# Six buffers and earlier loads for the expert results between two layers, and twelve key copies moved to GpSimd's queue

## The chip, the cores and the metric

One Trainium2 chip. The program runs on 8 cores, each with its own TensorE (matrix products, called PE in the rows), VectorE (DVE), ScalarE (ACT), GpSimd (POOL) and SyncE (SP, which here only issues transfers). The metric is the device time in microseconds of the slowest core; less is better. The cores don't talk to each other.

## The reference

A transformer block with three sublayers, in float32, on x of 2 sequences x 1024 tokens x 512:

```
x = x + 0.5 * ffn(layernorm(x))
x = x + attn(layernorm(x))
x = x + 0.5 * ffn(layernorm(x))

ffn:  8 experts, the two best of softmax(h @ router.T) per token, weights made to sum to 1
      y_e = (silu(h @ gate_e.T) * (h @ up_e.T)) @ down_e.T          (352 hidden)
      out = sum over the two chosen of weight * y_e
attn: 16 heads of 32, softmax(q k^T / sqrt(32)) v over 1024 keys, then @ w_out.T + b_out
```

## The kernel before

Each core owns 256 queries of one sequence. Keys and values need all 1024 tokens of it, so a core computes the first ffn for all 1024 (eight tiles of 128 tokens), attention for its 256, and the second ffn for its 256 (two tiles). Matrix products are made of three passes with operands split in a high and a low part: ScalarE writes the high part (`gu_hi`, `hT_hi`, `kT_hi`, `outT_hi`), VectorE subtracts it and writes the low part (`gu_lo` and so on). The names `gu_hi` and `gu_lo` also hold the split attention weights, and parts of results.

There is no scheduler: each engine has its own program, written out in order, and semaphores tie them. The order between the layers stands in lists: `key_order` for TensorE, `ACT_PARTS` and `ACT_BETWEEN` for ScalarE, `DVE_PARTS` (L223) for VectorE. SyncE and GpSimd issue transfers in the order of their code; each works off one queue, and a wait holds all that is behind it.

The stretch that matters lies between the first ffn and the attention, some 165 to 262 us of the profiled execution:

- The results of the experts 0 to 6 go, weighted later, to `y_rows` in HBM, two rows for each token. A **pair** is the two rows of each token of one tile, 128 x 2 x 512 floats, 512 KB. `load_pairs` (L651) loads a pair; `combine` (L1585) adds both halves to `x_sb`, two VectorE instructions a pair (L1589, L1591), and raises `pairs_added`. There are two buffers, `pair[:, t % 2]`, so pair t is loaded when pair t - 2 is combined. The pairs 6 and 7 are issued by SyncE behind `stack_queries(0)` (L763).
- The results of expert 7, the last, don't go through HBM. `mark_own` builds 0/1 matrices `is_row`, `own_low` (L1631 in the rows) splits the results, `own_rows` (L2241) on TensorE brings them to their tokens, and `add_own` (L1636) adds them to `x_sb`.
- When a couple of tiles is complete, VectorE makes the variance (`var`: L1274 and on), ScalarE the root, VectorE the reciprocal (`rstd`: L1285 to L1291), ScalarE the normalized tile; TensorE transposes it (`hT2`), and it is split into `hT_hi`, `hT_lo`. The unit `V split` splits the value weights, `K split` the key weights; `Q`, `K` and `V` units are products with them, `max` units the block maxima of the scores.
- The scores need keys and queries stacked. `stack_head` (L600 in the rows) copies 32 rows of one head of a group three times (high, low, high part) into `kst`, 64 KB each; a half of a group's keys is four heads, 12 copies. `stack_keys` issues them from SyncE, but for the fourth head of group 0's second half (`BY_POOL`), which GpSimd issues (L911). `stack_queries` does the same for the queries. The sixteen rows of `kst` from 96 on hold two marks for each of the eight key blocks; these key rows are written once (L906, GpSimd) and spread over all heads by one transfer (L766).

```
            wait_gu_split(sp, K_ITEM)
            sp.wait_ge(key_rows_ready, 1)
            sp.dma_start(rows_of[:, 1:, :], rows_of[:, 0:1, :].to_broadcast([2 * TT, 2 * HG - 1, TOK])).then_inc(key_rows_in, 16)

            stack_keys(0, 0)
            stack_queries(1)
            stack_keys(0, 1)
            stack_keys(1, 0)
            load_gu(O_ITEM)
            stack_keys(1, 1)
```

The first `max` unit of a group waits on TensorE for all twelve copies of the group's first half.

Of the kernel before, what the change touches and what calls it, by code (L numbers as in the profile page):

```python
# [36 lines left out]
P = 128  # L37
BANK = 512
# [3 lines left out]
CHOSEN = 2  # L42
# [71 lines left out]
def macaron_block(nc, x, w_gu, w_dn, w_router, w_attn, b_out, consts, key_blocks, h_rows, y_rows, out):  # L114
# [93 lines left out]
    def value_units(*ts):  # L208
# [15 lines left out]
        [("own", 0), ("own", 1), ("var", 0), ("rstd", 0), ("pair", 2), ("pair", 3)] + tiles(0, 1),  # L224
        [("own", 2), ("own", 3), ("var", 1), ("Q", 0), ("rstd", 1), ("K split",), ("own", 4), ("own", 5)] + tiles(2, 3),
        [("pair", 4), ("V split",), ("K", 0, 0), ("pair", 5), ("var", 2), ("Q", 1), ("rstd", 2), ("pair", 6), ("pair", 7)] + tiles(4, 5),
# [27 lines left out]
    with ExitStack() as ctx:  # L254
# [109 lines left out]
        with ExitStack() as att:  # L364
# [6 lines left out]
            qst = sb(att, "qst", [P, HEADS, QUERIES], F32R)  # L371
            kst = sb(att, "kst", [P, 2, HG, TOK], F32R)
# [32 lines left out]
        pair_in, pairs_added = [sem(f"pair_in{n}") for n in range(2)], sem("pairs_added")  # L405
# [218 lines left out]

        def h_tile(m, t):
            return h_sb[:, t, :] if t < 4 else h_more[:, t - 4, :]
# [4 lines left out]
        def _(sp):  # L631
# [19 lines left out]
            def load_pairs(m):  # L651

                for slot in range(2):
                    scattered = [n for b, n in blocks.uses.items() if blocks.slot[b] == slot and b[0] == m and b not in blocks.kept]
                    sp.wait_ge(y_out[slot], 16 * max(scattered))
                if m == 0:
                    for n in range(2):
                        sp.wait_ge(short_out[n], 16 * len(range(n, OWN, 2)))
                    sp.wait_ge(filled, 16 * 3)
                tiles = y_rows.rearrange("(c t p) d -> t p c d", c=CHOSEN, p=P)  # L660
                for t in range(TILES[m] - (PER if m == 0 else 0)):
                    n = (0, TT)[m] + t
                    if n >= 2:

                        sp.wait_ge(pairs_added, n - 1)
                    sp.dma_start(pair[:, t % 2, :, :], tiles[t]).then_inc(pair_in[t % 2], 16)
                    if m == 0 and t == 3:
                        load_gu(V_ITEM)
# [92 lines left out]
            for t in range(TT - PER, TT):  # L761
                sp.wait_ge(pairs_added, t - 1)
                sp.dma_start(pair[:, t % 2, :, :], y_rows.rearrange("(c t p) d -> t p c d", c=CHOSEN, p=P)[t]).then_inc(pair_in[t % 2], 16)  # L763
            wait_gu_split(sp, K_ITEM)
            sp.wait_ge(key_rows_ready, 1)
# [5 lines left out]
            stack_keys(1, 0)  # L771
# [32 lines left out]
        def _(pool):  # L804
# [104 lines left out]
            pool.wait_ge(key_rows_ready, 1)  # L909
            wait_drained(pool, ("K", 0, HALVES - 1))  # L910
# [20 lines left out]
        def _(act):  # L931
# [224 lines left out]
            def unit(u):  # L1156
                if u[0] == "hT2":
                    hi(u, hT_hi[:, :, u[1] * P:(u[1] + 1) * P], unit_bank(u).rearrange("p (c q) -> p c q", c=KC))
# [71 lines left out]
        def _(dve):  # L1230
# [334 lines left out]
            def wide_finish(i, before):  # L1565
# [12 lines left out]
                if e == OWN:  # L1578
                    mark_own(2)
                    for b in blocks.plain[0][i - 2:i + 1]:  # L1580
                        own_low(b)
                    for t in range(PER):
                        combine(0, t)

            def combine(m, t):  # L1585

                n = (0, TT)[m] + t
                dve.wait_ge(pair_in[t % 2], 16 * (n // 2 + 1))
                link(v.scalar_tensor_tensor(out=x_sb[:, t, :], in0=pair[:, t % 2, 0, :], scalar=pair_weight[:, t, 0:1],  # L1589
                                            in1=x_sb[:, t, :], op0=ALU.mult, op1=ALU.add))  # L1590
                v.scalar_tensor_tensor(out=x_sb[:, t, :], in0=pair[:, t % 2, 1, :], scalar=pair_weight[:, t, 1:2],  # L1591
# [170 lines left out]
            def own_unit(u):  # L1762
# [3 lines left out]
                elif u[0] == "pair":  # L1766
                    if u[1] in (PER * 2, PER * 2 + 1):

                        dve.wait_ge(x_added, u[1] + 1)
                    combine(0, u[1])  # L1770
                elif u[0] == "var":
                    dve.wait_ge(x_added, (u[1] + 1) * PER)
# [600 lines left out]
```

## Time and profile before

| what | value |
|---|---|
| runs of the kernel before | 461.53, 463.8, 495.76 us (median 463.8) |
| profiled execution, its own time | 462.03 us |
| its span, slowest core (core 5) | 460.2 us; the cores span 449.5 to 460.2 us |
| TensorE busy | 410.9 us, 89% of the span |
| VectorE busy | 312.6 us, 68% |
| ScalarE busy | 213.8 us, 46% |
| GpSimd busy | 110.8 us, 24% |
| chain that ended last, by engine | PE 60%, DVE 16%, DMA 9%, issue 5%, SPq 5% |

Busy shares are means over stages with different limits. The chain goes back from the last instruction, at each step to what released it; "SPq" in it is time in which SyncE's queue was issuing, "issue" time in which an engine waited for nothing that the profile shows. Times inside the profile count from the start of the span of the slowest core.

### The profile page before, as it was taken

The numbers are of one execution on the slowest core, as the hardware profiler recorded it, in microseconds if no ns is written. First come the engines' busy times: TensorE is split into PE (matmuls) and PEld (weight loads), VectorE is DVE, ScalarE is ACT, GpSimd is POOL, SyncE is SP. The second block draws the span as 40 slices with busy tenths as digits, with TensorE's granted clock in tenths as the row PEclk, the third lists the DMA queues.
The fourth block names the chain that finished last, engine by engine and source line by source line (L and its number), as shares of the span: only waits on it lengthen the run. The fifth ranks groups of instructions, "written<-read, shape, count | busy, mean of one in ns | idle before, by whom it ended". The sixth has DMA issues, their size and how long they took to land.

```text
span 460.2 us, 7991 instructions; the slowest of 8 cores (449.5 to 460.2 us)
## 1 busy us (share of the span) xinstructions
PE 410.9 (89%) x2931; PEld 320.7 (70%) x2931; DVE 312.6 (68%) x726; ACT 213.8 (46%) x350; POOL 110.8 (24%) x124
## 2 busy tenths in 40 slices
PE   3887999999999889999898799998988977799995
PEld 3576988988998778587676566665554666677862
DVE  3976557755753737999745377698998764567545
ACT  1734355655553636324421735437566143365730
POOL 0005043344336220000001024152345302033100
PEclk9897999999999989999999899999989999799999
DMA  7983345765765542536613722133860787489222
GB/s 211 339 219 100 131 140 208 255 188 174 240 216 175 206 147 95 180 117 155 115 47 99 173 62 62 44 70 80 255 194 1 204 264 204 49 259 281 88 65 96
DMA packets 23157, 71.43 MB, mean 155 GB/s; under 512 B 4879, under 2 KB 7439, under 8 KB 20546
## 3 DMA queue, kind: packets, MB, share of 16 engines
q1 hardware_dynamic: 18898, 59.11, 43.4%
q0 software_dynamic: 4208, 11.67, 9.3%
q8 instruction: 28, 0.46, 0.4%
q14 instruction: 23, 0.19, 0.2%
HBM read 53.91 MB, written 9.44 MB: 138 GB/s over the span
## 4 chain that ended last, share of the span: by engine, by line
PE 60%; DVE 16%; DMA 9%; issue 5%; SPq 5%; ACT 3%; POOL 1%; DVEq 0%; POOLq 0%; ACTq 0%
PE ps L1839 27%; PE ps L2004 8%; DMA rows<-h_rows,token_row 5%; PE ps L2214 4%; SPq L600 4%; PE ps L2057 3%; PE ps L2186 3%; PE ps L1935 3%; DVE block_max L1688 3%; DMA x_sb<-x 2%; PE ps L2226 2%; DVE gu_lo L1248 2%; DMA pair<-y_rows 1%; PE ps L2291 1%; PE ps L2194 1%
## 5 line engine op out<-in xcount | busy, mean ns | idle before, releaser
L1248 DVE TENSOR_TENSOR gu_lo<-gu_raw,gu_hi 128x704 fp32r<-128x704 f32 (+1 forms) x67 | 55.2, 854 | 27.8 <-ACT gu_hi L940 19.6
L813 POOL DMA_INDIRECT rows<-h_rows,token_row x31 | 35.7, 1152 | 102.0 <-DVE result_row L1388 93.6
L1688 DVE TENSOR_REDUCE block_max<-ps 128x4 f32<-128x512 f32 x64 | 42.2, 686 | 19.4 <-PE ps L2186 18.8
L940 ACT ACTIVATE gu_hi<-gu_raw 128x704 fp32r<-128x704 f32 (+1 forms) x68 | 49.7, 756 | 11.7 <-PE ps L2291 9.3
L1210 ACT ACTIVATE pair<-ps 128x1024 f32<-128x1024 f32 x32 | 32.6, 1022 | 22.9 <-PE ps L2226 22.8
L921 POOL TENSOR_TENSOR x_sb<-x_sb,block_weight 128x256 f32<-128x256 f32 x27 | 20.3, 750 | 76.6 <-DVE block_weight L1731 76.1
L1839 PE MATMUL ps<-rowsT_hi,gu_hi 128*128 128x288 f32 (+1 forms) x192 | 35.5, 308 | 2.2 <-issue 2.2
L823 POOL DMA_INDIRECT y_rows<-y_sb,result_row x20 | 21.2, 1059 | 65.7 <-ACT y_sb L1034 62.3
L1034 ACT ACTIVATE y_sb<-ps 128x512 f32<-128x512 f32 (+1 forms) x29 | 15.0, 521 | 44.7 <-PE ps L2057 22.9
L2004 PE MATMUL ps<-dn_hi,actsT 128*128 128x512 f32 (+3 forms) x102 | 35.8, 408 | 0.0
L1856 PE MATMUL ps<-const 128*128 128x128 f32 x194 | 28.4, 307 | 7.2 <-DVE counts L1648 7.2
L1839 PE MATMUL ps<-rowsT_lo,gu_hi 128*128 128x288 f32 (+1 forms) x192 | 34.5, 302 | 0.4 <-issue 0.4
L2186 PE MATMUL ps<-kst,qst 96*128 96x512 f32 x64 | 28.1, 464 | 6.9 <-DVE block_max L1688 3.6
L1839 PE MATMUL ps<-rowsT_hi,gu_lo 128*128 128x288 f32 (+1 forms) x192 | 33.8, 298 | 0.1
L1856 PEld LDWEIGHTS ps<-const 128*128 128x128 f32 x194 | 26.8, 219 | 7.5 <-DVE counts L1648 7.2
L1449 DVE TENSOR_TENSOR rowsT_lo<-ps,rowsT_hi 128x512 fp32r<-128x512 f32 (+1 forms) x32 | 18.8, 587 | 18.6 <-ACT rowsT_hi L994 18.3
L1839 PEld LDWEIGHTS ps<-rowsT_hi,gu_hi 128*128 128x128 f32 (+1 forms) x192 | 28.4, 185 | 3.5 <-issue 2.6
L1839 PEld LDWEIGHTS ps<-rowsT_lo,gu_hi 128*128 128x128 f32 (+1 forms) x192 | 28.6, 186 | 0.6 <-issue 0.6
L1839 PEld LDWEIGHTS ps<-rowsT_hi,gu_lo 128*128 128x128 f32 (+1 forms) x192 | 28.4, 184 | 0.2 <-issue 0.2
L2186 PEld LDWEIGHTS ps<-kst,qst 96*128 96x128 f32 x64 | 11.8, 188 | 20.7 <-DVE block_max L1688 13.9
L1935 PE MATMUL ps<-const,rows 128*128 128x128 f32 (+1 forms) x124 | 18.6, 274 | 8.5 <-DMA rows<-h_rows,token_row 7.7
L1467 DVE TENSOR_TENSOR acts<-silu,ps 128x288 f32<-128x288 f32 (+1 forms) x24 | 10.9, 453 | 21.4 <-PE ps L1839 12.9
(208 smaller groups left out, 879.0 us busy)
## 6 DMA issues: line engine op xcount, KB each, us to landing
gu_raw<-w_gu SPq DMA_DIRECT2D x14, 1408.0 KB
dn_raw<-w_dn SPq DMA_DIRECT2D x12, 768.0 KB
pair<-y_rows SPq DMA_DIRECT2D x10, 512.0 KB, 5.2
kst<-kT_hi SPq DMA_DIRECT2D x62, 64.0 KB, 2.0
gu_raw<-w_attn SPq DMA_DIRECT2D x3, 1024.0 KB
dn_more<-w_dn SPq DMA_DIRECT2D x4, 768.0 KB, 11.2
x_sb<-w_gu SPq DMA_DIRECT2D x2, 1408.0 KB, 9.1
x_sb<-x SPq DMA_DIRECT2D x4, 512.0 KB, 7.8
```

The lines of the kernel that those rows point to most:

```text
L813: nc.gpsimd.indirect_dma_start(out=rows[0:rows_of_block, slot, :], out_offset=None, in_=h_rows, in_offset=bass.IndirectOffsetOnAxis(ap=tok ...
L823: nc.gpsimd.indirect_dma_start(out=y_rows, out_offset=bass.IndirectOffsetOnAxis(ap=result_row[:, e, k:k + 1], axis=0), in_=y_sb[:, slot, : ...
L921: nc.gpsimd.tensor_tensor(weight_total[:, g % 2, :], weight_total[:, g % 2, :], block_weight[:, step % 2, :], ALU.add).then_inc(totals_add ...
L940: nc.scalar.activation(gu_hi[:, j % 2, cols], gu_raw[place][:, cols], ACT.Copy).then_inc(gu_hi_done, 1)
L1210: nc.scalar.activation(probsT[:, step % 2, :, :].rearrange("p h q -> p (h q)"), ps[:, banks, :].rearrange("p b q -> p (b q)"), ACT.Exp, sc ...
L1248: v.tensor_tensor(gu_lo[:, j % 2, cols], gu_raw[raw_place(j)[0]][:, cols], gu_hi[:, j % 2, cols].bitcast(F32), ALU.subtract).then_inc(gu_l ...
L1688: v.tensor_reduce(block_max[:, q, half * HALF_BLOCKS:(half + 1) * HALF_BLOCKS, h], bank.rearrange("p (j k) -> p j k", k=P), AX.X, ALU.max) ...
L1839: mm = pe.matmul(to, lhs(c, a), rhs(c, b), start=n == 0, stop=n == len(parts) - 1)
L1856: pe.matmul(ps[:, bank, 0:P], ident, ident, start=True, stop=True)
L1935: mm = pe.transpose(rows_bank(b)[:, c * many:(c + 1) * many], rows[0:many, slot, c * P:(c + 1) * P], ident[0:many, 0:many])
L2004: mm = pe.matmul(ps[0:SHORT if k == 2 else P, Y_BANKS[k], :], wide_acts(actsT_lo if a else actsT_hi, c)[:, PLACE[k]], (dn_lo if b else dn_ ...
L2186: mm = pe.matmul(bank, qst[0:STACK, g * HG + h, q * P:(q + 1) * P], kst[0:STACK, g % 2, h, half * BANK:(half + 1) * BANK], start=True, sto ...
```

## The change

Six places for pairs take the place of two: two in `pair`, two in `gu_raw1`, a weight buffer that is free once the last expert's weights are split, and two in a new buffer `pair_late` that lies in the memory of `kst`. The first four pairs are loaded one after the other; 4 and 5 when 0 and 1 are combined; 6 and 7 when 2 and 3 are, with the value weights' load ahead of them. The loads of 6 and 7 no longer stand behind `stack_queries(0)`. Since `pair_late` lies in `kst`, SyncE now waits for all eight pairs before it spreads the key rows. VectorE combines 0 and 1 before `own_low`, 2 and 3 after it, 4 and 5 where 2 and 3 stood; where 4 and 5 stood, nothing is left. ScalarE's first `hT2` waits for four combined pairs. GpSimd instead of SyncE issues the twelve copies of group 1's first half of keys, ahead of the three that it had.

```diff
     DVE_PARTS = [
-        [("own", 0), ("own", 1), ("var", 0), ("rstd", 0), ("pair", 2), ("pair", 3)] + tiles(0, 1),
+        [("own", 0), ("own", 1), ("var", 0), ("rstd", 0), ("pair", 4), ("pair", 5)] + tiles(0, 1),
         [("own", 2), ("own", 3), ("var", 1), ("Q", 0), ("rstd", 1), ("K split",), ("own", 4), ("own", 5)] + tiles(2, 3),
-        [("pair", 4), ("V split",), ("K", 0, 0), ("pair", 5), ("var", 2), ("Q", 1), ("rstd", 2), ("pair", 6), ("pair", 7)] + tiles(4, 5),
+        [("V split",), ("K", 0, 0), ("var", 2), ("Q", 1), ("rstd", 2), ("pair", 6), ("pair", 7)] + tiles(4, 5),
...
+            with ExitStack() as late:
+                sb(late, "below_pairs", [P, 2 * TOK])
+                pair_late = sb(late, "pair_late", [P, 2, CHOSEN, D])
             kst = sb(att, "kst", [P, 2, HG, TOK], F32R)
...
+        def pair_place(m, t):
+
+            return t if m == 0 and t < 4 else t - 2 if m == 0 and t >= 6 else t % 2
+
+        def pair_tile(m, t):
+            place = pair_place(m, t)
+            if place < 2:
+                return pair[:, place, :, :]
+            if place < 4:
+                return gu_raw[1][:, (place - 2) * CHOSEN * D:(place - 1) * CHOSEN * D].rearrange("p (c d) -> p c d", c=CHOSEN)
+            return pair_late[:, place - 4, :, :]
...
+                for t in range(TILES[m]):
+                    if m == 0 and t == 2:
+                        wait_gu_split(sp, OWN)
+                    elif m == 0 and t in (4, 5):
+                        sp.wait_ge(pairs_added, t - 3)
+                    elif m == 0 and t >= 6:
+                        if t == 6:
+                            load_gu(V_ITEM)
+                            sp.wait_ge(y_full, blocks.n[0, OWN, LAST[0]])
+                        sp.wait_ge(pairs_added, t - 3)
+                    elif m:
+                        sp.wait_ge(pairs_added, TT)
+                    sp.dma_start(pair_tile(m, t), tiles[t]).then_inc(pair_in[pair_sem(m, t)], 16)
...
             stack_queries(0)
-            for t in range(TT - PER, TT):
-                sp.wait_ge(pairs_added, t - 1)
-                sp.dma_start(pair[:, t % 2, :, :], y_rows.rearrange("(c t p) d -> t p c d", c=CHOSEN, p=P)[t]).then_inc(pair_in[t % 2], 16)
             wait_gu_split(sp, K_ITEM)
+            sp.wait_ge(pairs_added, TT)
             sp.wait_ge(key_rows_ready, 1)
...
             stack_keys(0, 1)
-            stack_keys(1, 0)
             load_gu(O_ITEM)
...
             pool.wait_ge(key_rows_ready, 1)
+            wait_drained(pool, ("K", 1, 0))
+            for h in range(HG):
+                stack_head(nc.gpsimd, 1, h, stack_in[1], slice(0, BANK))
             wait_drained(pool, ("K", 0, HALVES - 1))
...
                 if u[0] == "hT2":
+                    if u[1] == 0:
+                        act.wait_ge(pairs_added, 2 * PER)
...
                     mark_own(2)
+                    for t in range(PER):
+                        combine(0, t)
                     for b in blocks.plain[0][i - 2:i + 1]:
                         own_low(b)
-                    for t in range(PER):
+                    for t in range(PER, 2 * PER):
                         combine(0, t)
```

How it moves instructions. VectorE at the end of the last expert, before (gu_lo<-ps is `own_low`, x_sb<-pair `combine`, x_sb<-ps `add_own`):

```order
L1623 TENSOR_TENSOR is_row<-shifted,const 128x1024 [waits up_full,rows_full]
L1631 TENSOR_TENSOR gu_lo<-ps,gu_hi 32x2x256 [waits y_copied]
L1631 TENSOR_TENSOR gu_lo<-ps,gu_hi 128x512 [waits y_copied] x2
L1589 SCALAR_TENSOR_TENSOR x_sb<-pair,pair_weight,x_sb 128x512 [waits pair_in0]
L1591 SCALAR_TENSOR_TENSOR x_sb<-pair,pair_weight,x_sb 128x512 [waits dve_step]
L1589 SCALAR_TENSOR_TENSOR x_sb<-pair,pair_weight,x_sb 128x512 [waits pair_in1,pairs_added]
L1591 SCALAR_TENSOR_TENSOR x_sb<-pair,pair_weight,x_sb 128x512 [waits dve_step]
L1636 SCALAR_TENSOR_TENSOR x_sb<-ps,own_weight,x_sb 128x512 [waits own_full,pairs_added]
```

And now, at the same place:

```order
L1656 TENSOR_TENSOR is_row<-shifted,const 128x1024 [waits up_full,rows_full]
L1622 SCALAR_TENSOR_TENSOR x_sb<-pair,pair_weight,x_sb 128x512 [waits pair_in0]
L1624 SCALAR_TENSOR_TENSOR x_sb<-pair,pair_weight,x_sb 128x512 [waits dve_step]
L1622 SCALAR_TENSOR_TENSOR x_sb<-pair,pair_weight,x_sb 128x512 [waits pair_in1,pairs_added]
L1624 SCALAR_TENSOR_TENSOR x_sb<-pair,pair_weight,x_sb 128x512 [waits dve_step]
L1664 TENSOR_TENSOR gu_lo<-ps,gu_hi 32x2x256 [waits y_copied,pairs_added]
L1664 TENSOR_TENSOR gu_lo<-ps,gu_hi 128x512 [waits y_copied] x2
L1622 SCALAR_TENSOR_TENSOR x_sb<-gu_raw,pair_weight,x_sb 128x512 [waits pair_in2]
L1624 SCALAR_TENSOR_TENSOR x_sb<-gu_raw,pair_weight,x_sb 128x512 [waits dve_step]
```

Two pairs have moved ahead of `own_low`, and two others, out of `gu_raw1`, stand behind it.

SyncE from the first group's queries to the first group's keys, before (qst is queries, kst<-kst the key rows, kst<-kT the key copies):

```order
L754 DMA qst<-outT_hi 32x2x256 x2
L754 DMA qst<-outT_lo 32x2x256
L763 DMA pair<-y_rows 128x2x512 [waits pairs_added] x2
L766 DMA kst<-kst 16x7x1024 [waits key_rows_ready,gu_lo_done]
L600 DMA kst<-kT_hi 32x512 [waits unit_drained]
```

And now:

```order
L782 DMA qst<-outT_hi 32x2x256 x2
L782 DMA qst<-outT_lo 32x2x256
L792 DMA kst<-kst 16x7x1024 [waits key_rows_ready,pairs_added,gu_lo_done]
L603 DMA kst<-kT_hi 32x512 [waits unit_drained]
L603 DMA kst<-kT_lo 32x512
```

The two loads are gone from there, and the key rows wait for `pairs_added`.

GpSimd after its first ffn, now (before, only the first cast and the last three copies stood there):

```order
L931 CAST kst<-key_rows 16x1024 [waits const_in,x_added]
L603 DMA kst<-kT_hi 32x512 [waits unit_drained,key_rows_ready]
L603 DMA kst<-kT_lo 32x512
L603 DMA kst<-kT_hi 32x512 x2
L603 DMA kst<-kT_lo 32x512
L603 DMA kst<-kT_hi 32x512 x2
L603 DMA kst<-kT_lo 32x512
L603 DMA kst<-kT_hi 32x512 x2
L603 DMA kst<-kT_lo 32x512
L603 DMA kst<-kT_hi 32x512
L603 DMA kst<-kT_hi 32x512 [waits unit_drained]
L603 DMA kst<-kT_lo 32x512
```

Twelve copies have come ahead of the three.

## Rows read from the trace of the kernel before

**Rows 1.** Chain of waits, 155 to 265 us: by line; start us, us, what.

```profile
by line: PE ps L1839 25.8%; SPq L600 16.8%; PE ps L2004 9.1%; DMA pair<-y_rows 5.5%; issue 4.7%; DVE gu_lo L1248 4.3%; DMA kst<-kT_hi 3.7%; DVE x_sb L1591 3.5%; PE ps L2186 3.3%; DVE x_sb L1589 3.2%; DVE block_max L1688 3.1%; PE ps L2194 2.
...
214.99 4.11 SPq L600
...
226.01 2.01 DMA kst<-kT_hi
```

**Rows 2.** Timeline of VectorE: start us, us, instruction, [idle before <- releaser].

```profile
182.64 2.09 DVE L1631 TENSOR_TENSOR gu_lo<-ps,gu_hi 32x512 fp32r<-32x512 f32 x3 [1.25 <-ACT gu_hi L1042]
184.65 0.74 DVE L1589 SCALAR_TENSOR_TENSOR x_sb<-pair,pair_weight,x_sb 128x512 f32<-128x512 f32 x1
...
187.79 1.50 DVE L1636 SCALAR_TENSOR_TENSOR x_sb<-ps,own_weight,x_sb 128x512 f32<-128x512 f32 x2
...
193.95 0.75 DVE L1589 SCALAR_TENSOR_TENSOR x_sb<-pair,pair_weight,x_sb 128x512 f32<-128x512 f32 x1 [0.19 <-DMA pair<-y_rows]
...
208.69 2.50 DVE L1248 TENSOR_TENSOR gu_lo<-gu_raw,gu_hi 128x512 fp32r<-128x512 f32 x4
...
213.27 1.29 DVE L1274 BATCH_NORM_STATS2 stats<-x_sb 128x6 f32<-128x512 f32 x2
...
215.55 0.16 DVE L1285 RECIPROCAL ln<-ln 128x2 f32<-128x2 f32 x1
...
216.40 0.75 DVE L1589 SCALAR_TENSOR_TENSOR x_sb<-pair,pair_weight,x_sb 128x512 f32<-128x512 f32 x1
...
220.01 0.75 DVE L1589 SCALAR_TENSOR_TENSOR x_sb<-pair,pair_weight,x_sb 128x512 f32<-128x512 f32 x1 [2.08 <-DMA pair<-y_rows]
```

**Rows 3.** Timeline of TensorE: the waits before maxima.

```profile
228.16 0.93 PE L2186 MATMUL ps<-kst,qst 96*128 96x512 f32 x3 [1.82 <-DMA kst<-kT_hi]
...
249.18 1.18 PE L2186 MATMUL ps<-kst,qst 96*128 96x512 f32 x4 [1.15 <-DVE block_max L1688]
...
257.78 0.47 PE L2186 MATMUL ps<-kst,qst 96*128 96x512 f32 x1 [1.03 <-DMA kst<-kT_hi]
```

**Rows 4.** The tile `pair`, 160 to 262 us: issues (ns min/median/max, first, last), landing.

```profile
L666 SPq DMA_DIRECT2D pair<-y_rows x6: 359/360/461, 175.1 to 195.5; - x6
...
DMA to landing us min/median/max: 3.4/5.0/6.7
```

**Rows 5.** Timeline of ScalarE: value weights' split, first values, root.

```profile
207.96 2.18 ACT L940 ACTIVATE gu_hi<-gu_raw 128x512 fp32r<-128x512 f32 x4
...
214.34 0.60 ACT L1184 ACTIVATE v_sb<-ps 128x512 f32<-128x512 f32 x1 [3.35 <-PE ps L1839]
215.07 0.20 ACT L957 ACTIVATE ln<-ln 128x2 f32<-128x2 f32 x1
```

**Rows 6.** Timeline of SyncE's queue: the key rows.

```profile
213.72 0.60 SPq L766 DMA_DIRECT2D kst<-kst  x1
```

**Rows 7.** Line L600, 200 to 270 us: issue ns min/median/max, first, last.

```profile
L600 SPq DMA_DIRECT2D kst<-kT_hi x30: 507/575/1747, 214.4 to 263.9; - x30
L600 SPq DMA_DIRECT2D kst<-kT_lo x15: 575/575/4112, 215.0 to 263.3; - x15
L600 POOL DMA_DIRECT2D kst<-kT_hi x2: 528/546/563, 242.7 to 243.8; - x2
```

**Rows 8.** Timeline of VectorE: group 1's first half of keys.

```profile
238.62 0.69 DVE L1672 TENSOR_TENSOR kT_lo<-ps,kT_hi 128x512 fp32r<-128x512 f32 x1 [1.96 <-ACT kT_hi L1154]
```

**Rows 9.** Timeline of GpSimd: two gathers in the first ffn.

```profile
140.76 0.99 POOL L813 DMA_INDIRECT rows<-h_rows,token_row  x1 [0.27 <-issue]
142.01 1.62 POOL L813 DMA_INDIRECT rows<-h_rows,token_row  x1 [0.27 <-issue]
```

**Rows 10.** Timeline of VectorE at the same time.

```profile
141.92 1.68 DVE L1248 TENSOR_TENSOR gu_lo<-gu_raw,gu_hi 128x704 fp32r<-128x704 f32 x2
```

**Rows 11.** Stretches: us, busy us (count) by engine, PEclk granted, DMA share, GB/s.

```profile
163.60:166.40 2.80, 0.59 (x4) 0.62 (x5) 0.00 (x0) 0.60 (x1) 1.83 (x2) 1.00 0.29 98
166.40:169.80 3.40, 3.40 (x17) 3.40 (x16) 0.69 (x1) 1.56 (x3) 0.12 (x1) 0.50 0.61 119
```

More of the change, by code:

```diff
@@ L404, in macaron_block @@
         sweeps = [Sweep(lambda name: sem(f"sweep{m}_{name}")) for m in range(len(TILES))]
-        pair_in, pairs_added = [sem(f"pair_in{n}") for n in range(2)], sem("pairs_added")
+        pair_in, pairs_added = [sem(f"pair_in{n}") for n in range(4)], sem("pairs_added")
         filled, own_marked, own_lo, own_full = sem("filled"), sem("own_marked"), sem("own_lo"), sem("own_full")
@@ L623, in table_of, with pair_sem, wait_pair_loaded @@
             return ps[:, 6 if e < FIRST_LISTS[m] and e % 2 else 7, 0:TILES[m]]
+        def pair_place(m, t):
[7 more added lines that the diff above has]
+            return pair_late[:, place - 4, :, :]
+        def pair_sem(m, t):
+            return pair_place(m, t) - (2 if pair_place(m, t) >= 4 else 0)
+        def wait_pair_loaded(engine, m, t):
+            earlier = [(i, n) for i in range(m + 1) for n in range(TILES[i]) if (i, n) < (m, t)]
+            engine.wait_ge(pair_in[pair_sem(m, t)], 16 * (1 + sum(pair_sem(*n) == pair_sem(m, t) for n in earlier)))
         def h_tile(m, t):
@@ L660, in load_pairs @@
                 tiles = y_rows.rearrange("(c t p) d -> t p c d", c=CHOSEN, p=P)
[L661 to L668, printed above, removed]
+                for t in range(TILES[m]):
[11 more added lines that the diff above has]
+                    sp.dma_start(pair_tile(m, t), tiles[t]).then_inc(pair_in[pair_sem(m, t)], 16)
             def store_h(m):
@@ L1587, in combine @@
                 n = (0, TT)[m] + t
-                dve.wait_ge(pair_in[t % 2], 16 * (n // 2 + 1))
-                link(v.scalar_tensor_tensor(out=x_sb[:, t, :], in0=pair[:, t % 2, 0, :], scalar=pair_weight[:, t, 0:1],
+                wait_pair_loaded(dve, m, t)
+                of = pair_tile(m, t)
+                link(v.scalar_tensor_tensor(out=x_sb[:, t, :], in0=of[:, 0, :], scalar=pair_weight[:, t, 0:1],
                                             in1=x_sb[:, t, :], op0=ALU.mult, op1=ALU.add))
-                v.scalar_tensor_tensor(out=x_sb[:, t, :], in0=pair[:, t % 2, 1, :], scalar=pair_weight[:, t, 1:2],
+                v.scalar_tensor_tensor(out=x_sb[:, t, :], in0=of[:, 1, :], scalar=pair_weight[:, t, 1:2],
                                        in1=x_sb[:, t, :], op0=ALU.mult, op1=ALU.add).then_inc(pairs_added, 1)
@@ L1766, in own_unit @@
                 elif u[0] == "pair":
-                    if u[1] in (PER * 2, PER * 2 + 1):
-                        dve.wait_ge(x_added, u[1] + 1)
                     combine(0, u[1])
```

## The prediction

> **What bounds the kernel now.** The cores differ little (449.5 to 460.2 us) and TensorE is busy 89% of the span, but the change touches only the stretch between the layers, so I read that stretch alone, on the slowest core. First the chain of waits of 155 to 265 us: SyncE's queue holds 16.8% of it, with the key copies of L600 [rows 1]. So from 183 to 228 us the path is not TensorE's. Next VectorE's timeline: from 184.65 on it has hardly a gap. It idles 1.25 us at 181.4, before `own_low`, and 2.08 us before the last pair, which waits for its load [rows 2]. Last TensorE's timeline: it has done its fifth block of values at 226.34 and waits 1.82 us for the first keys' copies; it waits again, 1.03 us, at 257.78, for the second group's copies [rows 3]. In the end three things limit the stretch in turn: VectorE's order, then SyncE's issue of twelve copies, then TensorE.
>
> **The start of VectorE's stretch.** The pairs 0 and 1 now stand ahead of `own_low`. Their loads are not late: the first is issued at 175.1, as now, the second right behind it, and loads of pairs land 3.4 to 6.7 us after their issue [rows 4]. So combining starts when the third `is_row` ends, where the idle of 1.25 begins: 182.64 - 1.25 = 181.39. Two pairs take 187.79 - 184.65 = 3.14 [rows 2]: done at 184.53. `own_low` lasted from 182.64 to 184.65, 2.01, so it ends at 186.54 instead of 184.65. That is +1.89 for TensorE, whose matmuls of the own rows need all three parts. Pairs 2 and 3 follow, again 3.14, and the first own result is added at 189.68 instead of 187.79: +1.89 too. The filled gap of 1.25 is less than the 3.14 put into it, so what moved ahead delays its successor. Where pairs 2 and 3 were, pairs 4 and 5 are now, loaded after the combining of 0 and 1, some 10 us before. The wait of 0.19 for pair 3's load at 193.95 [rows 2] goes. From here everything on VectorE, ScalarE and TensorE is 1.7 late.
>
> **What the two pairs taken out of the middle buy.** Each is half of 3.14, 1.57. Pair 4 stood before the split of the value weights. VectorE's split follows ScalarE's, which began at 207.96, with 208.69 - 207.96 = 0.73 between them [rows 2, 5]. ScalarE waits there for queries that are 1.7 late, so VectorE starts at 208.69 + 1.7 = 210.4, with 1.6 of idle in pair 4's place: pair 4 buys nothing. Pair 5 stood ahead of `var` 2, which therefore starts at 213.4 rather than 213.27 + 1.7. But ScalarE takes the square root only after its first copy of values (214.34 + 0.60, then the root at 215.07 [rows 5]), and that copy waits for TensorE, which is 1.7 late. The root comes at 216.8 and is done at 217.0; the five small instructions after it take 216.40 - 215.55 = 0.85 [rows 2], and pair 6 starts at 217.85 instead of 216.40. So most of pair 5's gain is lost too.
>
> **The last two pairs.** Their loads now leave at about 188 and 190 and are long in, so the 2.08 us wait goes: 217.85 + 3.14 = 221.0, against 220.01 + 1.57 = 221.58 [rows 2]. The eight pairs are done 0.6 earlier than now.
>
> **The wait that the change adds on SyncE** decides the sum. `pair_late` lies in `kst`, so SyncE must see `pairs_added` at 8 before it spreads the key rows. Before, it did that at 213.72, right behind the issue of pair 7's load [rows 6]; now not before 221.0: 7.3 later. Queued behind it are the twelve copies of the first group's first half of keys, and TensorE's first maxima wait for all twelve. From the second copy (214.99) to the last (226.01) there were ten steps in 11.02 [rows 1]. In them lie one issue of 4.11 and one of 1.75 where the median is 0.575 [rows 7], 4.7 of stall; the rest is 0.63 a step. The last copy landed 2.01 after its issue [rows 1].
> New: 221.0 for the key rows, 0.65 to the first copy, 11 x 0.63 = 6.9 to the last, 2.0 to land: 230.6 with no stall. The trace has no such issue without a load ahead of it, so the stalls have two ends, 0 and 4.7. The 4.11 came just after a load of 512 KB and the key rows, and of the thirty copies of `kT_hi` in the stretch none took above 1.75 [rows 7]; the load is gone, so I drop it. One stall of 1.75, which has no such cause, I keep (+1.2). First maxima: 231.8 + 0.1 instead of 228.16, **+3.7**. TensorE itself would be there at 226.34 + 1.7 = 228.0, so the copies end last.
>
> **The copies given to GpSimd.** They start when the second group's first half of keys is split, 238.62 + 0.69 [rows 8] + 3.7 = 243.0. GpSimd's issues take 0.546 [rows 7], with a pace of the same size: twelve are out at 249.6 and in by 252. TensorE asked for them at 256.75, so its wait of 1.03 [rows 3] goes: **-1.0**. Three copies for the fourth head, which GpSimd issued already, now stand behind the twelve: 249.6 to 251.3, landed at 253.5. The maxima that need them are the last two of the four at 249.18 [rows 3], at about 249.8 + 3.7 = 253.5: **+0.2**, at most 0.5. SyncE is free 7 us earlier, but the next it issues waits for the keys' second half, so nothing comes of that. GpSimd's next work, in the first step of attention, is far behind.
> At this place a rule speaks against the change. The Trainium skill, DMA: Bandwidth & Descriptors, "Issuing engines are not separate DMA queues", says that transfers issued by several engines run on the same DMA engines and that only the sequencer's issue time is saved. By it the change could save twelve issue steps of SyncE and no transfer; the rows say that SyncE's steps are the longer part here, so by the rule as by the rows the sum has no more than the 1.03.
>
> **TensorE's clock.** After TensorE had idled 2.2 of 2.8 us, ahead of the last expert, the granted clock fell to 1.2 GHz for 3.4 us [rows 11]. The new wait before the first maxima is about 3.9. A fall costs at most half of 3.4, 1.7. VectorE paces TensorE in these maxima, so I take 0 and keep 1.7 for the range.
>
> **Sum:** 3.7 - 1.0 + 0.2 = +2.9, on the profiled execution's own 462.03: **465.0 us**. That execution lies between the two lower of the runs shown (461.53 and 463.8, the median), so against the median it is +1.2, 0.3%. A measurement of this kernel can tell about 2%, 9.3 us, from no change.
>
> **Rivals.**
> A, the gain comes through: VectorE is on the path, it loses two waits (1.25 and 2.08), and its chain runs earlier. For it: both waits are in the rows [rows 2]. Against it: the two places where ScalarE would hold VectorE, and SyncE's new wait. It decides when the last pair is combined: the copies land at 228.0, as now, if that is 221.0 - 3.7 = 217.3. If ScalarE's work came no later than now, pair 6 would start at 216.4 - 1.57 = 214.8 and the last pair end at 218.0; the first maxima are then 0.7 late without the wait of 1.03, and without the short stall 0.5 early. 462.03 - 1.0 - 0.5 = 460.5, 1 lower for a clock that does not fall elsewhere: 459.5.
> B, the long stall stays, because the 448 KB of key rows alone cause it: +3.5, 468.5. For it: the key rows are still right ahead of the copies. Against it: the load ahead of them is gone.
> C, GpSimd's issues are slow, and the copies for the fourth head come late. A gather on GpSimd took 1.62 where the one before took 0.99 [rows 9], while VectorE ran two subtractions with both inputs in SBUF [rows 10]. At 0.99 an issue, fifteen issues cost 15 x 0.44 = 6.6 more: **471.6, slower by 2%**; at 0.97 and more it is beyond. For it: the three issues of the trace ran while VectorE was idle. Against it: in 243 to 251 VectorE has a split that reads PSUM [rows 8] and maxima out of PSUM, none with two inputs in SBUF.
> The Trainium skill, SBUF — State Buffer, "SBUF: two separate sides", has a rule of this kind: GpSimd can't write descriptors while VectorE holds the port that they share, and a DMA of about 620 ns then takes about 3100 ns; by that figure the fifteen would cost 37 us as an upper estimate. Rows 9 and 10 agree in direction, with +0.63.
> D, the loads are not early: pairs 2 and 3 come late since four loads of 512 KB run at once. They are wanted at 186.5, 10 us after their issue, and the slowest took 6.7 [rows 4]: nearly excluded, 466.
>
> **How the numbers follow.** Forecast 58% (462.5 to 467), A 12%, B 15%, C 8%, D 3%, B and C together (475) 4%. Faster by over 2%: 2%, if A has a part that I don't see. Slower: half of C and B with C, 7%. Within: 91%. The range takes in A's time below and C's above without its tail: 459.5 to 471.
>
> **What would show it.** Right: combining starts near 181.4, `own_low` ends near 186.5, VectorE idles over 1 us before the value weights' split; SyncE issues the key rows within 0.1 of the last combining, near 221; the copies then go at 0.6 with no issue over 2; first maxima near 231 to 232; no wait at the second group's first maxima. Wrong: a key-row spread before 218 (A), an issue of 3 to 4 us among the twelve copies (B), issues on GpSimd of 0.9 and more (C).

## The result, and the profile after

The changed kernel is slower: 476.09 us (median of 475.81, 480.07, 476.36 and 471.5) against 463.33 for the kernel before, a ratio of 1.0269 with a 95% interval of 1.0193 to 1.0344 (two disturbed runs, 480.07 here and 495.76 before, are left out of it). The forecast was 465.0, no change, and its range ended at 471. The profiled execution took 475.81; its slowest core is core 0, which ends its third `is_row` at 181.10 where the core shown of before ended it at 181.39, so that the times below can be laid beside those rows.

The chain of waits, by line, and its pieces that answer to [rows 1]:

```profile
by line: PE ps L1870 24.1%; PE ps L2272 15.5%; SPq L603 11.6%; PE ps L2217 5.5%; DMA pair<-y_rows 5.5%; DMA y_rows<-pair,result_row 4.3%; DMA kst<-kT_hi 3.7%; issue 3.1%; DMA pair<-y_sb 3.1%; PE ps L1881 2.6%; PE ps L2035 2.1%; SPq L710 1.7
...
188.53 15.59 PE ps L2272 x30
...
231.19 4.18 SPq L603
...
241.94 2.01 DMA kst<-kT_hi
```

L2272 is `own_rows`, which had no place of weight in the chain before. Now thirty of its matmuls are on it for 15.59 us. The stretches of TensorE around them say why (us, busy us and count by engine, granted clock, DMA share, GB/s):

```profile
175.00:188.80 13.80, 9.69 (x54) 7.60 (x53) 10.88 (x17) 7.04 (x12) 0.00 (x0) 1.00 0.65 189
188.80:205.80 17.00, 17.00 (x39) 9.56 (x37) 9.45 (x21) 2.32 (x4) 1.03 (x1) 0.50 0.51 156
205.80:240.00 34.20, 30.51 (x159) 24.33 (x158) 24.85 (x57) 14.41 (x26) 0.00 (x0) 1.00 0.27 48
240.00:250.20 10.20, 6.12 (x14) 4.43 (x15) 2.49 (x4) 0.00 (x0) 0.00 (x0) 0.50 0.42 103
```

The granted clock, here as a share of the full 2.4 GHz, fell to 0.50, 1.2 GHz, as the own rows began and stayed there for 17.0 us in which TensorE was busy all the time; a second fall of 10.2 us lies at the first maxima. On the kernel before the clock was 1.00 from the own rows to the first maxima on every core. TensorE's waits, which answer to [rows 3]:

```profile
188.53 0.55 PE L2272 MATMUL ps<-gu_hi,is_row 32*128 32x512 f32 x1 [4.11 <-DVE gu_lo L1664]
...
244.09 2.35 PE L2217 MATMUL ps<-kst,qst 96*128 96x512 f32 x4 [6.91 <-DMA kst<-kT_hi]
...
268.47 2.05 PE L2217 MATMUL ps<-kst,qst 96*128 96x512 f32 x4 [1.31 <-DMA kst<-kT_hi]
...
281.84 0.50 PE L2217 MATMUL ps<-kst,qst 96*128 96x512 f32 x1 [0.20 <-ACT x_sb L1209]
```

Each fall has an idle ahead of it: 4.11 us before the own rows, 6.91 before the first maxima, where 1.82 stood. The second group's first maxima (281.84) no longer wait for copies. VectorE, against [rows 2]:

```profile
183.26 0.75 DVE L1622 SCALAR_TENSOR_TENSOR x_sb<-pair,pair_weight,x_sb 128x512 f32<-128x512 f32 x1 [2.17 <-DMA pair<-y_rows]
...
186.51 1.87 DVE L1664 TENSOR_TENSOR gu_lo<-ps,gu_hi 32x512 fp32r<-32x512 f32 x3
...
194.71 0.75 DVE L1669 SCALAR_TENSOR_TENSOR x_sb<-ps,own_weight,x_sb 128x512 f32<-128x512 f32 x1 [1.97 <-PE ps L2272]
...
219.50 2.50 DVE L1278 TENSOR_TENSOR gu_lo<-gu_raw,gu_hi 128x512 fp32r<-128x512 f32 x4 [1.45 <-ACT gu_hi L968]
...
229.10 0.75 DVE L1624 SCALAR_TENSOR_TENSOR x_sb<-pair_late,pair_weight,x_sb 128x512 f32<-128x512 f32 x1
```

The first pair came 2.17 us late, and then VectorE, which had hardly a gap before, waits for TensorE's own rows. SyncE's queue, against [rows 6], and the issues of the key copies (min, median, max in ns), against [rows 7]:

```profile
229.92 0.59 SPq L792 DMA_DIRECT2D kst<-kst  x1
230.55 0.60 SPq L603 DMA_DIRECT2D kst<-kT_hi  x1
231.19 4.18 SPq L603 DMA_DIRECT2D kst<-kT_lo  x1
```

```profile
L603 SPq DMA_DIRECT2D kst<-kT_hi x22: 517/591/1409, 230.5 to 283.4; - x22
L603 SPq DMA_DIRECT2D kst<-kT_lo x11: 590/591/4180, 231.2 to 282.7; - x11
L603 POOL DMA_DIRECT2D kst<-kT_hi x10: 523/526/563, 258.2 to 265.2; - x10
```

The key rows leave when the last pair is combined, 229.85, and the long issue of 4.2 us is still among the copies.

**All eight cores.** The cores of one program differ, and the time is that of the slowest, so I read three distances on each: from the end of the third `is_row` to TensorE's first own row, from there to the first maxima, and from those to the end of the core's span. Means of before and after: 3.5 and 5.6; 43.6 and 52.7; 231.0 and 230.4. So the loss lies wholly ahead of the first maxima, 2.2 us in a later start and 9.1 from the own rows on; behind them the cores are 0.6 faster, which leaves 10.7 in the mean. On the cores 2 and 3 the clock did not fall in 180 to 215 us, and the second distance is 48.2 and 47.3; on the other six it fell there, and the distance is 53.2 to 57.4.

### The profile page after: what moved, and what is told of

Read it like the earlier page. It is cut to its first block, busy times and chain, and to the rows that moved or that the text cites. A ratio compares the mean times of both kernels' runs of the same rounds, so it can differ in the third digit from the quotient of the medians.

```text
span 474.0 us, 7991 instructions; the slowest of 8 cores (458.9 to 474.0 us)
## 1 busy us (share of the span) xinstructions
PE 418.7 (88%) x2931; PEld 324.4 (68%) x2931; DVE 312.3 (66%) x726; ACT 212.7 (45%) x350; POOL 116.0 (24%) x136
## 4 chain that ended last, share of the span: by engine, by line
PE 66%; DVE 13%; DMA 7%; issue 5%; SPq 4%; ACT 4%; POOL 0%; DVEq 0%; ACTq 0%; POOLq 0%
PE ps L1870 29%; PE ps L2035 6%; PE ps L2088 4%; PE ps L2272 4%; PE ps L2245 4%; PE ps L2217 4%; SPq L603 3%; PE ps L1966 3%; DVE block_max L1721 2%; PE ps L2257 2%; DMA pair<-y_rows 2%; DMA x_sb<-x 1%; PE ps L1887 1%; PE ps L2322 1%; DMA y_rows<-pair,result_row 1%
## 5 line engine op out<-in xcount | busy, mean ns | idle before, releaser
L2217 PE MATMUL ps<-kst,qst 96*128 96x512 f32 x64 | 29.7, 493 | 11.6 <-DMA kst<-kT_hi 9.4
L848 POOL DMA_INDIRECT y_rows<-y_sb,result_row x20 | 20.2, 1012 | 62.3 <-ACT y_sb L1062 60.2
L2257 PE MATMUL ps<-qst,kst 112*128 112x256 f32 x128 | 22.1, 296 | 2.0 <-DVE qst L1730 2.0
```

The costliest lines, as they stand in the source:

```text
L848: nc.gpsimd.indirect_dma_start(out=y_rows, out_offset=bass.IndirectOffsetOnAxis(ap=result_row[:, e, k:k + 1], axis=0), in_=y_sb[:, slot, : ...
L2217: mm = pe.matmul(bank, qst[0:STACK, g * HG + h, q * P:(q + 1) * P], kst[0:STACK, g % 2, h, half * BANK:(half + 1) * BANK], start=True, sto ...
L2257: mm = pe.matmul(ps[:, SCORE_BANK + 2 * (step % 2) + h // 2, h % 2 * QUERIES:(h % 2 + 1) * QUERIES], kst[0:MAXIMA, g % 2, h, kt * P:(kt + ...
```

## The experiments

Theory I: the idle that the two pairs put ahead of the own rows lets the clock fall, and the fall costs 6 to 9 us. Theory II: SyncE's wait for all pairs, with the long stall behind it, makes the loss, and the clock is by the way. The kernels are compared with the kernel before on the same chip; "own rows to maxima" is the second distance above, the lowest and the highest of eight cores; "fallen" counts the cores whose clock was below 1.00 in 180 to 215 us.

| kernel | median, us | ratio to before, 95% interval | own rows to maxima, us | fallen |
|---|---|---|---|---|
| before | 460.45 to 463.33 | 1 | 42.7 to 44.5 | 0 |
| changed | 476.09 | 1.0269, 1.0193 to 1.0344 | 47.3 to 57.4 | 6 |
| `own_first` | 472.73 | 1.0234, 1.0176 to 1.0292 | 51.9 to 53.9 | 8 |
| `warm_own` | 470.07 | 1.0210, 1.0140 to 1.0280 | 47.2 to 47.5 | 0 |
| `four_places` | 466.12 | 1.0110, 1.0074 to 1.0146 | 41.1 to 50.1 | 6 |
| `gpsimd_alone` | 461.2 | 1.0003, 0.9978 to 1.0028 | 42.9 to 44.3 | 0 |
| `rows_behind` | 473.17 | 1.0264, 1.0191 to 1.0337 | 43.7 to 53.2 | 6 |
| `far_six` | 466.79 | 1.0072, 1.0030 to 1.0113 | 41.1 to 50.1 | 7 |
| `far_six_warm` | 463.46 | 1.0037, 1.0008 to 1.0066 | 41.1 to 50.0 | 1 |
| `early_far` | 460.2 | 0.9956, 0.9927 to 0.9984 | 41.1 to 41.2 | 0 |
| `reorder_alone` | 470.6 | 1.0214, 1.0131 to 1.0297 | 42.8 to 51.8 | 4 |
| `wait_alone` | 467.94 | 1.0166, 1.0110 to 1.0222 | 47.7 to 49.5 | 0 |
| `pool_first` | 459.89 | 0.9981, 0.9953 to 1.0010 | 41.1 to 41.2 | 0 |
| `early_only` | 457.99 | 0.9931, 0.9900 to 0.9962 | 41.1 to 41.2 | 0 |

### own_first

```diff
-                    for t in range(PER):
-                        combine(0, t)
                     for b in blocks.plain[0][i - 2:i + 1]:
                         own_low(b)
-                    for t in range(PER, 2 * PER):
+                    for t in range(2 * PER):
                         combine(0, t)
```

> The changed kernel with `own_low` ahead of the pairs 0 and 1 again. Theory I (the clock): the idle that the two pairs put ahead of TensorE's own rows, 1.76 us on five of the eight cores, is what lets the granted clock fall there; without it the clock stays at 1.00 until the wait before the first maxima, 14 to 24 us at 0.50 go, and with them half of that, some 7 us, and the 1.9 us of the later start: 476.1 - 9 = 467. Theory II (the waits alone): the clock falls for another reason, and SyncE's wait for all pairs and its long stall make the loss; then only the start comes back, 476.1 - 1.9 = 474. In both, the first maxima still wait some 6 us for the key copies.

The time hardly moved, and 472.73 is nearer to Theory II's 474 than to Theory I's 467. But the condition of both forecasts did not come about. The edit did not restore the order of before: four pairs now stand between `own_low` and the first `add_own`, and the idle went one step on. On core 1, TensorE and its stretches:

```profile
194.53 1.82 PE L1879 MATMUL ps<-const,h_sb 128*128 128x128 f32 x8 [2.42 <-ACT h_sb L999]
```

```profile
167.60:194.90 27.30, 24.71 (x131) 18.45 (x130) 22.57 (x39) 11.85 (x22) 1.92 (x2) 1.00 0.68 190
194.90:201.70 6.80, 6.80 (x25) 5.15 (x24) 5.99 (x12) 1.68 (x4) 0.00 (x0) 0.50 0.41 153
```

The clock held through these own rows and fell at the first transposes, behind 2.42 us of idle there; on all eight cores an idle of 2.42 to 2.46 stands at that place. That the fall went along with the idle speaks for Theory I, the time does not, and another kernel has to decide.

### warm_own

```diff
-    WARM_OWN, WARM_QUERIES = 6, 2
+    WARM_OWN, WARM_QUERIES = 20, 2
```

> The changed kernel with 20 instead of 6 of the small matmuls that TensorE runs ahead of the own rows, whose results nobody uses; they fill the idle of 1.76 us, at 0.11 each, and nothing else is moved. Theory I: the granted clock stays at 1.00 through the own rows on the cores where the idle was 1.76 (on those where a pair landed late and it was 2.6 to 4.1, it may still fall), some 7 us come back: 469. Theory II: the clock falls all the same, 476; where it does not fall but the time stays, the clock cost nothing.

The table's row and one core's stretch (core 3, the slowest) show it: the clock is 1.00 in 180 to 215 us on all eight cores, and own rows to maxima is 47.2 to 47.5 on all of them, close to the 47.3 and 48.2 of the two cores of the changed kernel that did not fall.

```profile
180.00:215.00 35.00, 34.13 (x188) 25.97 (x187) 30.22 (x61) 12.54 (x21) 1.03 (x1) 1.00 0.48 151
```

```profile
233.67 2.35 PE L2217 MATMUL ps<-kst,qst 96*128 96x512 f32 x4 [6.02 <-DMA kst<-kT_hi]
```

The wait before the maxima is untouched, 6.02. Filling the idle kept the clock up: that the fall comes of the idle is shown. In the time it gives 470.07; its interval overlaps the changed kernel's, so the size is read from the cores, some 6 to 10 us on each that fell (53.2 to 57.4 against 47.3). The small matmuls also overran the idle: each unit of the constant is two of them, 40 in 4.63 us in place of 12 in 1.50, so 3.1 us came in and not 1.5. In the mean the own rows began 0.8 us later than in the changed kernel.

### four_places

```diff
-            return t if m == 0 and t < 4 else t - 2 if m == 0 and t >= 6 else t % 2
+            return t if m == 0 and t < 4 else t % 2
...
-                        sp.wait_ge(pairs_added, t - 3)
+                        sp.wait_ge(pairs_added, t - 1)
...
-            sp.wait_ge(pairs_added, TT)
             sp.wait_ge(key_rows_ready, 1)
```

> The changed kernel with four places for pairs instead of six: the pairs 6 and 7 go to the places of 4 and 5, and SyncE does not wait for all pairs before it spreads the key rows. The key rows then go some 8 us earlier, right behind the first queries' copies. Theory II: the wait of 6 to 7 us before the first maxima goes wholly, to about 0 to 1, and with it the fall of the clock at the first maxima: 476.1 - 6 - 2 = 468. Theory I: the clock in the own rows still falls and makes TensorE late, so TensorE is there no earlier than now; the wait goes too, 469 to 470. If VectorE's order alone sets the first maxima, the time stays at 476. The long issue of some 4 us among the copies should stay if the key rows make it.

The wait before the first maxima is gone on all cores (core 0 here: no bracket behind 237.65), while the long issue stays:

```profile
237.65 0.86 PE L2211 MATMUL ps<-kst,qst 96*128 96x512 f32 x3
```

```profile
222.98 0.59 SPq L786 DMA_DIRECT2D kst<-kst  x1
...
224.25 4.19 SPq L600 DMA_DIRECT2D kst<-kT_lo  x1
```

Two cores did not fall and took 41.1 us to the maxima, six fell and took 47.2 to 50.1: Theory I's part alone. So both theories hold, each for a part: the wait is worth about 6 us (47.3 with it, 41.1 without, both on cores that did not fall in the own rows), a fall 6 to 9. Part of these 6 us is a gain over the kernel before, which took 43.6 in the mean.

### gpsimd_alone

```diff
+            wait_drained(pool, ("K", 1, 0))
+            for h in range(HG):
+                stack_head(nc.gpsimd, 1, h, stack_in[1], slice(0, BANK))
             wait_drained(pool, ("K", 0, HALVES - 1))
...
             stack_keys(0, 1)
-            stack_keys(1, 0)
```

> The kernel before with nothing but the twelve copies of the second group's first half of keys moved from SyncE to GpSimd. If GpSimd issues them at its pace of 0.55, the wait of 1.03 before the second group's first maxima goes and the fourth head's copies, behind the twelve, cost some 0.2 to 1.3: 462 to 464, no change from 463.3. If its issues are slow in this place (0.99), 470.

No change, between -1.0 and +1.3 us by the interval; the forecast's -0.8 lies in it. GpSimd's issues took 503 to 568 ns: there is no slow issue, and rival C falls. The rule of the Trainium skill, SBUF — State Buffer, "SBUF: two separate sides", by which the prediction worked out 37 us, does not come into play here.

### rows_behind

```diff
-            sp.dma_start(rows_of[:, 1:, :], rows_of[:, 0:1, :].to_broadcast([2 * TT, 2 * HG - 1, TOK])).then_inc(key_rows_in, 16)
             stack_keys(0, 0)
+            sp.dma_start(rows_of[:, 1:, :], rows_of[:, 0:1, :].to_broadcast([2 * TT, 2 * HG - 1, TOK])).then_inc(key_rows_in, 16)
```

> The changed kernel with the transfer of the key rows behind the twelve copies of the first half of keys instead of ahead of them; the copies still wait for all eight pairs. If the key rows' transfer is what holds one issue among the copies for 4.2 us, no issue is over 2 us, the last copy goes 4.2 us earlier (0.6 for the key rows' own issue and 3.6 of the stall), the wait before the first maxima falls from 6 to about 2, and of the +12.8 us against the kernel before some 4 go: +9. If the stall belongs to the first copies whatever is ahead of them, it is there again and the time stays at +12.8.

The issues of the twelve copies on core 7, the slowest:

```profile
L603 SPq DMA_DIRECT2D kst<-kT_hi x8: 560/575/577, 224.8 to 232.8; - x8
L603 SPq DMA_DIRECT2D kst<-kT_lo x4: 575/576/1826, 225.4 to 232.2; - x4
```

None is over 2 us on any core, where the kernels with the key rows ahead of the copies have one of 2.6 to 4.6 on each, mostly 4.2; the wait before the maxima fell from 6.3 to 2.8 us in the mean. The key rows' transfer makes the stall, without any load ahead of it. The time did not tell: 1.0264, with an interval that holds both the expected +9 and no gain; six cores fell in the own rows here too, and one such core sets the time.

### far_six and far_six_warm

```diff
-                sb(late, "below_pairs", [P, 2 * TOK])
+                sb(late, "below_pairs", [P, HG * TOK])
...
-            sp.wait_ge(pairs_added, TT)
             sp.wait_ge(key_rows_ready, 1)
-            sp.dma_start(rows_of[:, 1:, :], rows_of[:, 0:1, :].to_broadcast([2 * TT, 2 * HG - 1, TOK])).then_inc(key_rows_in, 16)
             stack_keys(0, 0)
+            sp.wait_ge(pairs_added, TT)
+            sp.dma_start(rows_of[:, 1:, :], rows_of[:, 0:1, :].to_broadcast([2 * TT, 2 * HG - 1, TOK])).then_inc(key_rows_in, 16)
```

and in `far_six_warm` also

```diff
-    WARM_OWN, WARM_QUERIES = 6, 2
+    WARM_OWN, WARM_QUERIES = 13, 2
```

> The changed kernel with the two new places in the second group's half of the key buffer, so that the copies of the first group wait for no pairs, and with the key rows, which then wait for the pairs, behind the copies. VectorE's order is that of the changed kernel. The wait before the first maxima and the fall of the clock there should go, as with four places, and the long stall too; the idle of 1.76 us ahead of the own rows and the fall of the clock there stay on most cores. Theory I and II added: +5 to +6 against the kernel before, as with four places (+5.7), since TensorE and not the copies then ends last. If the stall counted beside it, +2.

> The same with 13 instead of 6 of the small matmuls ahead of the own rows, which fill the 1.76 us of TensorE's idle (0.22 each) and not more. If the two causes are all there is, nothing is left of the loss: the clock stays at 1.00 from the own rows to the first maxima, TensorE does not wait there, and the time is that of the kernel before, -1 to +1. If a third cause is in it, +3 or more stays.

With the wait and the stall gone +0.7% is left (+3.3 us), somewhat less than expected; with the idle filled as well +0.4%, 1.7 us (0.4 to 3.1). In `far_six_warm` seven cores took 41.1 us from the own rows to the maxima; core 4, where an idle of 1.96 was left, fell and took 50.0. The two kernels differ in the small matmuls alone, and on the seven cores the own rows begin at the same place, 5.1 us after `is_row`, as on most cores of `far_six`; so this is the cleaner proof that the idle makes the fall, seven cores fallen against one. The time lies between the two values of the expectation. On the seven cores the maxima come 0.9 us sooner after `is_row` than in the mean of before, on core 4 they come 9.8 later. That this one core is what remains is argued, not shown: in the profiled execution core 2, which did not fall, was the slowest. A third cause of a microsecond or two is not excluded.

### early_far

VectorE's order is that of before; the diff against the kernel before, shortened:

```diff
+            return t % 4 if m == 0 else t % 2
...
+                    if m == 0 and t == 2:
+                        sp.wait_ge(y_full, blocks.n[0, OWN, LAST[0]])
+                    elif m == 0 and t >= 4:
+                        if t == 6:
+                            load_gu(V_ITEM)
+                        sp.wait_ge(pairs_added, t - 3)
...
             stack_keys(0, 0)
+            sp.wait_ge(pairs_added, TT)
+            sp.dma_start(rows_of[:, 1:, :], rows_of[:, 0:1, :].to_broadcast([2 * TT, 2 * HG - 1, TOK])).then_inc(key_rows_in, 16)
```

The new buffer lies as in `far_six`, and GpSimd has the twelve copies.

> The kernel before with VectorE's order as it was and only SyncE and GpSimd changed: four places (two in `pair`, two in the second group's half of the key buffer), the pairs 6 and 7 loaded when 2 and 3 are combined instead of behind the first queries' copies, the key rows behind the first twelve copies, and the second group's first twelve copies on GpSimd. It has no idle ahead of the own rows, so the clock should not fall there; the wait for the last pair (2.08 us), the one for the first copies (0.1 to 1.8) and the one for the second group's copies (1.03) go. If VectorE's order is what ends, -1 to -3; if TensorE has the slack in neither place, 0.

It is faster than the kernel before by 0.2 to 0.7%, 2.0 us in the middle: 41.1 us from the own rows to the maxima on every core and no fall there.

### reorder_alone and wait_alone

Each is one line of the change put alone into the kernel before:

```diff
+                    for t in range(PER):
+                        combine(0, t)
                     for b in blocks.plain[0][i - 2:i + 1]:
                         own_low(b)
-                    for t in range(PER):
-                        combine(0, t)
```

```diff
+            sp.wait_ge(pairs_added, TT)
             sp.wait_ge(key_rows_ready, 1)
```

> The kernel before with one thing changed: VectorE combines the pairs 0 and 1 ahead of `own_low`. The forecast's term for this was +1.9, a later start and nothing else. Theory I: TensorE idles some 1.8 us or more ahead of the own rows, the granted clock falls there to 0.50 for 13 to 20 us on most cores, 6 to 9 us of the time, with the later start +7 to +10. If the clock stays at 1.00, +2.

> The kernel before with one thing changed: SyncE waits for all eight pairs before it spreads the key rows. The pairs are done some 8 us after the key rows went before, so the twelve copies and with them the first maxima come 7 to 8 us later, with a wait there of 8 to 9 us in place of 1.0. If nothing after them catches up, as in the changed kernel, +7 to +8, and 1 to 3 more where the clock falls in the wait: +8 to +10. The forecast's way of reckoning, with the long stall dropped, would give +4.

The reorder alone costs 2.1% (1.3 to 3.0), five times the forecast's 1.9 us. Core 3 fell and core 7 did not, behind idles of the same size (first own row on core 3, then core 3's stretch; then the same of core 7):

```profile
184.21 0.47 PE L2241 MATMUL ps<-gu_hi,is_row 32*128 32x512 f32 x1 [1.76 <-DVE gu_lo L1631]
```

```profile
185.20:205.70 20.50, 20.50 (x51) 12.78 (x50) 11.34 (x25) 3.12 (x6) 1.03 (x1) 0.50 0.38 121
```

```profile
180.64 0.47 PE L2241 MATMUL ps<-gu_hi,is_row 32*128 32x512 f32 x1 [1.75 <-DVE gu_lo L1631]
```

```profile
180.60:205.00 24.40, 24.36 (x125) 17.70 (x126) 19.68 (x43) 8.11 (x15) 1.04 (x1) 1.00 0.40 126
```

Four cores fell; they took 48.9 to 51.8 us to the maxima, the other four 42.8 to 43.6.

The wait alone costs 1.7% (1.1 to 2.2). On core 2, SyncE and then the first maxima:

```profile
219.14 0.60 SPq L767 DMA_DIRECT2D kst<-kst  x1
219.78 4.19 SPq L600 DMA_DIRECT2D kst<-kT_hi  x1
```

```profile
232.54 2.34 PE L2187 MATMUL ps<-kst,qst 96*128 96x512 f32 x4 [6.63 <-DMA kst<-kT_hi]
```

The wait there is 6.9 us in the mean of the cores, where it was 1.0, and the maxima come 5.0 us later after the own rows. The two parts alone add up to more than the whole, 17.6 us to 12.4, though within their intervals; with a time that the slowest of eight cores sets, parts need not add.

### pool_first and early_only

Both against `early_far`. `pool_first` puts the three copies ahead of the twelve on GpSimd, `early_only` the twelve back on SyncE:

```diff
-            wait_drained(pool, ("K", 1, 0))
-            for h in range(HG):
-                stack_head(nc.gpsimd, 1, h, stack_in[1], slice(0, BANK))
             wait_drained(pool, ("K", 0, HALVES - 1))
             stack_head(nc.gpsimd, *BY_POOL, stack_by_pool, slice(BANK, TOK))
+            wait_drained(pool, ("K", 1, 0))
+            for h in range(HG):
+                stack_head(nc.gpsimd, 1, h, stack_in[1], slice(0, BANK))
```

```diff
             stack_keys(0, 1)
+            stack_keys(1, 0)
...
-            wait_drained(pool, ("K", 1, 0))
-            for h in range(HG):
-                stack_head(nc.gpsimd, 1, h, stack_in[1], slice(0, BANK))
```

> The version that was faster than the kernel before (`early_far`), with GpSimd's three copies for the fourth head of the first group ahead of its twelve for the second group instead of behind them. If these three are what the second-half maxima of the first group wait for, the waits there of 1.07 and 1.26 us shrink by some 1.5 together, and the time by 0.5 to 1.5: -2.5 to -3.5 against the kernel before. If VectorE paces these maxima, nothing.

> `early_far` with the second group's first twelve copies back on SyncE. If the gain of `early_far` is the earlier first maxima (own rows to first maxima 41.1 us instead of 43.6), it stays: -2. If it came from GpSimd's copies, the time goes back to 0.

`pool_first` did not get faster: on core 1 the two waits grew from 1.07 and 1.26 us to 1.39 and 1.88, though the three copies left some 3 us sooner, so these are not what the maxima end on. `early_only` is the best kernel of all, 457.99 us, 0.4 to 1.0% faster than before. TensorE on core 3, without a wait at the first maxima, its stretch, and SyncE's key rows behind the twelve copies:

```profile
225.01 0.87 PE L2208 MATMUL ps<-kst,qst 96*128 96x512 f32 x3
```

```profile
183.84:225.01 41.17, 40.23 (x196) 30.36 (x197) 36.85 (x78) 15.09 (x28) 1.03 (x1) 1.00 0.62 155
```

```profile
217.49 0.57 SPq L603 DMA_DIRECT2D kst<-kT_hi  x1
218.37 0.63 SPq L789 DMA_DIRECT2D kst<-kst  x1
```

The gain is the earlier loads and the place of the key rows together, not GpSimd's copies; no run separates the two. Whether the copies cost something, as 0.9956 against 0.9931 would have it, is not settled: the intervals overlap, and `gpsimd_alone` shows nothing.

## Why the prediction was wrong

**Two steps failed.** The first is the one on TensorE's clock, put at 0 with at most 1.7 for the range, because one fall of 3.4 us was in the rows [rows 11]. It looked for idle only at the first maxima. The idle that decided was made by the change's first step: `own_low` delayed by two pairs is an idle of TensorE of 1.75 us and more, where it had 0.16, ahead of some 20 us in which it is busy without a gap. `warm_own` and `far_six_warm` show the cause, `reorder_alone` the size: 13.7 to 20.5 us at 0.50, 6 to 9 us of the time on each core that falls. The prediction had taken the length of one fall for the length of all.

The second is the size of SyncE's wait, from which the prediction dropped the long stall, and so came to +3.7. `wait_alone`, for which the same reckoning gives +4, cost 7.7 us (5.1 to 10.2), and the stall of 4.2 was in it. Which of the two weighs more in the time is not settled: without the fall 2.1% of loss is left (`warm_own`), without the wait 1.1% (`four_places`), while put alone into the kernel before the reorder costs 2.1% and the wait 1.7%, all with wide intervals.

The other terms:

- The start, +1.9: nearly right where the pair had landed. `own_low` ended 4.9 us after `is_row` on five cores, where 5.15 was reckoned, and the own rows began 1.6 later than before. On three cores, the slowest among them, the first pair was late and TensorE's idle was 2.6 to 4.1. The prediction had said that the loads of pairs 0 and 1 are not late; its rival D, called nearly excluded, was about 2 and 3. The rows of one core had the load issued 6.3 us ahead of its need; on core 0 of the changed kernel it was 4.1, and landing took 4.6 to 7.4 us. The rows' 3.4 to 6.7 were core 5's, too; on other cores of the kernel before a landing took up to 9.0.
- Pairs 4 and 5 buy little: right; VectorE waits 1.45 ahead of the values' split where 1.6 was reckoned, and 1.0 for the root.
- SyncE's wait: the place was right, the key rows leave within 0.1 us of the last pair. Its size was not: the long stall was there, 4.18, as rival B had it, and `rows_behind` shows that the key rows alone cause it. By what mechanism they do, no run shows. On the two cores without a fall the maxima came 5.8 us later after `is_row` than the mean of before, against 3.7 forecast and 7.2 with rival B.
- GpSimd's copies, -0.8: the pace (0.53) and the wait that goes were right; the sum is too small for the runs to tell from nothing. The +0.2 for the fourth head's copies is not settled: at 268.47 the maxima wait 1.31 us for copies, where before they waited 1.15 for VectorE, but in `pool_first`, with these three sooner, such waits did not shrink.

Rival B and the fall together, 7.2 - 0.8 and 6 to 9 for a core that falls, make +12 to +15, where the runs have +9 to +16; the 6 to 9 were measured only afterwards.

Open stays why an idle of 1.75 us brought a fall on four cores of `reorder_alone` and none on the other four, and why the clock stayed at 0.50 for 13.7 us and more in the own rows and for 3.4 elsewhere. No run was made on it.

## What to carry to other kernels

Of a step that is moved ahead of another, ask what idle it makes on TensorE and what stands behind that idle, and price a possible fall of the clock over the whole stretch behind it, not by the length of a fall seen elsewhere; small matmuls that fill the idle test it with one number changed. A wait added to a queue costs all that is queued behind it, so give a borrowed buffer a place that the next transfers don't need: with VectorE's order of before, early loads into the other half of the buffer and the key rows behind the copies, a loss of 2.7% became a gain of 0.7%. A margin read on one core is not that of the other seven, and the slowest sets the time.

## What the runs showed of the hardware

- TensorE's granted clock stayed at 0.50 for up to 20.5 us in which TensorE was busy 20.50 of 20.50 us. The Trainium skill, TensorE: Matmul & The Clock Gate, "Part 1: The HAM clock gate (the "warmup" mystery)", says that the default state is the throttled one and that activity releases it; in these rows being busy by the profile's account did not release it for that long.
- One transfer of 448 KB inside SBUF, in rows of 4 KB, held one of SyncE's next three issues for 2.6 to 4.6 us, mostly 4.2, in every kernel where it stood ahead of the copies; with it behind them the longest of the twelve took 0.58 to 1.9 us.
